# Attribute stacks transposed by DMA, a third PSUM bank for picked rows, and the output finished in 25 chunks inside the loop of a graph layer

### What does this kernel compute?

```python
h = jnp.maximum(_layernorm(x, axis=-1), 0.0)
# inside the layer, with x = h:
w = relu(edge_attr @ W1.T + b1) @ W2.T + b2          # 103125 x 96
msg = w * h[src]
agg = jax.ops.segment_sum(msg, dst, num_segments=3125)
out = x + relu(h @ Ws.T + bs + agg @ Wn.T + bn)
```

### What does the change do?

The stacks are widened to 128 columns and a DMA from SBUF to SBUF on SyncE's queue transposes a whole half (16 tiles) into stackT; the transposes on TensorE and the copies on ScalarE are gone. The PSUM bank that this frees becomes a third bank for picks. The columns of hT are put in the order of the nodes, and x is loaded a second time with nodes laid out by chunks of 125 consecutive rows. In each unit after the first, one chunk is finished inside the loop: ScalarE copies its columns of hT, VectorE those of aggT, TensorE makes two products, VectorE adds x, and ScalarE's queue stores it. One chunk is left for the end. Since this relies on every destination of a chunk having been added by then, VectorE counts blocks whose first destination comes too early for it and adds the count to the flag that leads to the general path behind the loop.

The core of the diff (declarations, the general path and an iota of the chunk limits are left out):

```diff
 PEG = (3, 3)
+BANKS = 3
 SLOTS = 2 * BLOCK
...
 KS = KA + NPARTS
+KP = P
 assert AGGW >= N + WIN and KS <= P and 0 < REST <= HALF and TILES - UNITS * UNIT * BLOCK <= HTILES - PMAX
...
 def peg_bank(k, j):
-    return (j + k * PEG[0]) % 2
+    return (j + k * PEG[0]) % BANKS
 def peg_reuse(k, j):
...
         h_part = sb("h_part", [NP, NC, NPARTS, D], bf16)
-        hT = sb("hT", [D + 2, NC, NP])
+        hT = sb("hT", [D + 2, N])
+        hT_v = hT[0:D, :].rearrange("d (p c) -> d c p", c=NC)
         aggT = sb("aggT", [D, AGGW])
...
         nat_r = sb("nat_r", [P, HTILES, ED])
-        stack = [sb(f"stack{k}", [P, HTILES, KS], bf16) for k in range(2)]
+        stack = [sb(f"stack{k}", [P, HTILES, KP], bf16) for k in range(2)]
+        stackT = [sb(f"stackT{k}", [KP, HTILES, TILE], bf16) for k in range(2)]
         g_sb = [sb(f"gathered{k}", [P, HTILES, D]) for k in range(2)]
-        stackT = [sb(f"stackT{k}", [KS, BLOCK * TILE], bf16) for k in range(2)]
         r_sb = [sb(f"relu{k}", [D + 1, BLOCK * TILE]) for k in range(2)]
...
                 sp.dma_start(idx_sb[k][:, :], src[h]).then_inc(idx_in[k], 16)
+            def transpose(u, k):
+                h = 2 * u + k
+                sp.wait_ge(stack_done, h + 1)
+                sp.nop(nofuse=True)
+                wait_count(sp, l1_done, HALF * (h - 1))
+                sp.nop(nofuse=True)
+                sp.dma_start_transpose(stackT[k][:, :, :], stack[k][:, :, :].rearrange("p t f -> p (t f)")
+                                       ).then_inc(stackT_in[k], 16)
...
                 sp.dma_start(h_v[112:NP, c0:c1], h_sb[112:NP, c0:c1]).then_inc(h_out, 16)
-            with sp.Fori(1, UNITS) as u:
+            sp.dma_start(x_sb[0:112, :], x_rows[0:112, :]).then_inc(row_io, 16)
+            sp.dma_start(x_sb[112:NP, :], x_rows[112:NP, :]).then_inc(row_io, 16)
+            transpose(0, 0)
+            load_half(1, 0)
+            transpose(0, 1)
+            load_half(1, 1)
+            transpose(1, 0)
+            with sp.Fori(2, UNITS) as u:
                 load_half(u, 0)
+                transpose(u - 1, 1)
                 load_half(u, 1)
+                transpose(u, 0)
             load_half(UNITS, 0)
-            with sp.If(flag_on(sp) > 0):
+            transpose(UNITS - 1, 1)
+            transpose(UNITS, 0)
+            flag = flag_on(sp)
+            sp.wait_ge(fin_done, NC)
+            sp.dma_start(out[(NC - 1) * NP:NC * NP, :], fin_sb[:, :]).then_inc(row_io, 16)
+            sp.wait_ge(row_io, 32 + 16 * NC)
+            with sp.If(flag > 0):
                 def load_tile(t):
...
                 act.wait_ge(nat_in[k], 16 * u + 16)
-                wait_count(act, t_done, HALF * (2 * u + k - 1))
+                wait_count(act, stackT_in[k], 16 * u)
                 a.copy(stack[k][:, :, 0:3 * ED].rearrange("p t (n f) -> p t n f", n=3),
...
-            def copy_stack(u, s):
-                b = UNIT * u + s
-                act.wait_ge(t_done, b + 1)
-                wait_count(act, l1_done, b - 1)
-                a.copy(stackT[s % 2][:, :], ps_t[0:KS, 0:BLOCK * TILE]).then_inc(copy_done, 1)
             def relu(u, s):
...
                 a.activation(r_sb[s % 2][0:D, :], ps_l1[s % 2][0:D, :], ACT.Relu).then_inc(relu_done, 1)
+            def own_copy(c):
+                act.wait_ge(l2_done, UNIT * c + FINAL_S)
+                a.copy(own_chunk[:, :], hT[:, bass.ds(c * NP, NP)]).then_inc(own_done, 1)
+            def store(c):
+                act.wait_ge(fin_done, c + 1)
+                act.dma_start(out[bass.ds(c * NP, NP), :], fin_sb[:, :]).then_inc(row_io, 16)
...
                 n = min(4, NC - 4 * i)
-                a.copy(hT[0:D, 4 * i:4 * i + n, :],
+                a.copy(hT_v[:, 4 * i:4 * i + n, :],
                        ps_g[i % 2][0:D, 0:n * NP].rearrange("p (c n) -> p c n", c=n)).then_inc(node_sb, 1)
...
                 k, q = s // HALF, s % HALF
-                if not last or s + 1 < REST:
-                    copy_stack(*((u, s + 1) if s + 1 < UNIT else (u + 1, 0)))
                 early = known(u) and u == 0 and s < HALF
...
                     node_evacuate(2 * s + 1)
+                if s == OWN_S and not (known(u) and u == 0):
+                    own_copy(u - 1)
+                if s == STORE_S and not (known(u) and u == 0):
+                    store(u - 1)
             attr_hi(0, 0)
             attr_mid(0, 0)
-            copy_stack(0, 0)
             for s in range(UNIT):
...
                 last.then_inc(node_ps, 1)
-            def own(q):
-                for c in range(5):
-                    mm(ps_out[q][0:NP, c * D:(c + 1) * D], hT[:, 5 * q + c, :], ws_sb[:, :],
-                       start=(c == 0), stop=False)
-            def transpose(u, s):
-                b = UNIT * u + s
-                if s % HALF == 0:
-                    pe.wait_ge(stack_done, 2 * u + s // HALF + 1)
-                wait_count(pe, copy_done, b)
-                for j in range(BLOCK):
-                    last = nc.tensor.transpose(ps_t[0:KS, j * TILE:(j + 1) * TILE],
-                                               stack[s // HALF][:, (s % HALF) * BLOCK + j, :], ident_b[:, :])
-                last.then_inc(t_done, 1)
+            def final(c):
+                pe.wait_ge(own_done, c + 1)
+                mm(ps_fin, own_chunk[:, :], ws_sb[:, :], start=True, stop=False)
+                pe.wait_ge(chunk_done, c + 1)
+                mm(ps_fin, agg_chunk[:, :], wn_sb[:, :], start=False, stop=True).then_inc(fin_ps, 1)
             def layer1(u, s):
                 b = UNIT * u + s
-                pe.wait_ge(copy_done, b + 1)
+                k, q = s // HALF, s % HALF
+                if q == 0:
+                    pe.wait_ge(stackT_in[k], 16 * u + 16)
                 wait_count(pe, relu_done, b - 1)
-                mm(ps_l1[s % 2][0:D, :], w1_s[:, :], stackT[s % 2][:, :], start=True, stop=True).then_inc(l1_done, 1)
+                mm(ps_l1[s % 2][0:D, :], w1_s[:, :],
+                   stackT[k][0:KS, q * BLOCK:(q + 1) * BLOCK, :].rearrange("k t e -> k (t e)"),
+                   start=True, stop=True).then_inc(l1_done, 1)
             def layer2(u, s, j):
...
                     wait_count(pe, msg_done, b - 1)
+                    if s == FINAL_S - 1 and not (known(u) and u == 0):
+                        final(u - 1)
                 last = mm(ps_l2[s % 2][:, j * D:(j + 1) * D], r_sb[s % 2][:, j * TILE:(j + 1) * TILE],
...
                     node_task(2 * s + 1)
-            transpose(0, 0)
             for s in range(UNIT):
...
                     turn(u, s)
-            pe.wait_ge(own_rows, 1)
             for s in range(REST):
                 turn(UNITS, s, last=True)
-                if s == 0:
-                    pe.wait_ge(evac_done, peg_before(UNITS, 0))
-                    own(0)
-                    own(1)
             for j in range(BLOCK):
                 layer2(UNITS, REST - 1, j)
-            pe.wait_ge(relu_done, BLOCKS)
-            own(2)
             for j in range(BLOCK):
...
                 scatter(UNITS, REST - 1, j)
-            own(3)
-            pe.wait_ge(msg_done, BLOCKS - 1)
-            own(4)
-            with pe.If(flag_on(pe) > 0):
+            flag = flag_on(pe)
+            pe.wait_ge(msg_done, BLOCKS)
+            final(NC - 1)
+            with pe.If(flag > 0):
                 pe.wait_ge(agg_done, BLOCKS)
...
                                  base_b[:, :].unsqueeze(2).broadcast_to([P, BPAD, BLOCK]), ALU.subtract))
+            dve.wait_ge(early_done, 1)
+            v.tensor_tensor(early[:, :], base_b[0:1, 0:BLOCKS], lim[0:1, UNIT - CHUNK_S + 1:UNIT - CHUNK_S + 1 + BLOCKS],
+                            ALU.is_lt).then_inc(early_done, 1)
+            dve.wait_ge(early_done, 2)
+            v.tensor_reduce(n_early[:, :], early[:, :], AX.X, ALU.add).then_inc(early_sum, 1)
             dve.wait_ge(whi_done, 1)
...
                 wait_count(dve, scat_done, b - 1)
+                if s == FINAL_S - 1 and not (known(u) and u == 0):
+                    finish(u - 1)
                 v.tensor_tensor(msg[s % 2][:, :, :],
...
                     picks(nu, nk, q, 1)
+                if s == CHUNK_S + 1 and not (known(u) and u == 0):
+                    dve.wait_ge(chunk_done, u)
                 if adds:
                     aggregate(qu, qs, at)
+                if s == CHUNK_S and not (known(u) and u == 0):
+                    chunk(u - 1)
+            def chunk(c):
+                dve.wait_ge(agg_done, UNIT * c + UNIT + CHUNK_S - 1)
+                dve.wait_ge(l2_done, UNIT * c + FINAL_S)
+                v.tensor_copy(agg_chunk[:, :], aggT[:, bass.ds(c * NP, NP)]).then_inc(chunk_done, 1)
+            def finish(c):
+                dve.wait_ge(fin_ps, c + 1)
+                dve.wait_ge(row_io, 32 + 16 * c)
+                v.scalar_tensor_tensor(fin_sb[:, :], ps_fin, 0.0, x_sb[:, bass.ds(c, 1), :].rearrange("p c f -> p (c f)"),
```

(76 more changed lines are left out.)

4 lines of the change are left out of this document (2 added, 2 removed).

### Where does the old version spend its time?

The page is one execution under the profiler, slowest core; times in us unless marked ns, Lnnn a source line. Parts: engine busy times, 40 slices in busy tenths (PEclk is TensorE's granted clock), DMA queues, the critical chain, the costliest instruction groups (busy, mean ns, idle before and its releaser), DMA issues.

```text
span 884.8 us, 24916 instructions
## 1 busy us (share of the span) xinstructions
PE 838.6 (95%) x8048; PEld 754.7 (85%) x8048; DVE 558.1 (63%) x2235; ACT 315.3 (36%) x530; POOL 645.7 (73%) x674
## 2 busy tenths in 40 slices
PE   0589999999999999999999999999999999999997
PEld 0478888889889898889889889888888888888897
DVE  6666666666666666566666666665666666666651
ACT  3624333333343333333334333333343343333330
POOL 4877777777777777777777777777777777777750
PEclk9889999999999999999999999999999999999997
DMA  5223232232222232232232222222322222322211
GB/s 158 48 54 72 53 67 58 55 69 55 54 70 55 54 71 53 55 69 55 54 70 53 55 69 55 60 64 53 67 58 53 68 56 53 71 53 55 55 33 55
DMA packets 44689, 53.90 MB, mean 61 GB/s; under 512 B 19851, under 2 KB 33254, under 8 KB 44676
## 3 DMA queue, kind: packets, MB, share of 16 engines
q0 software_dynamic: 21088, 32.43, 18.8%
q1 hardware_dynamic: 23588, 21.31, 7.8%
HBM read 51.29 MB, written 2.40 MB: 61 GB/s over the span
## 4 chain that ended last, share of the span: by engine, by line
PE 91%; POOL 3%; issue 2%; DVE 1%; DMA 1%; SPq 0%; DVEq 0%; ACT 0%; POOLq 0%
PE ps_g L519 52%; PE ps_l L492 17%; PE ps_ag L504 10%; PE ps_t L477 5%; PE ps_l L485 5%; POOL gathered L306 3%; PE ps_l L606 1%; DMA x_sb<-x_in 1%; PE ps_g L606 1%; DVE pick L707 1%; DMA h_rows<-h_sb 0%; PE ps_l L468 0%; POOL tmp_n L316 0%; PE ps_g L468 0%; POOL h_sb L320 0%
## 5 line engine op out<-in xcount | busy, mean ns | idle before, releaser
L306 POOL DMA_INDIRECT gathered<-h_rows,idx x659 | 637.3, 967 | 205.2 <-issue 194.4
L519 PE MATMUL ps_g<-h_part,pick 125*128 125x288 bf16 x3675 | 681.6, 286 | 8.0 <-DVE gathered L726 1.8
L519 PEld LDWEIGHTS ps_g<-h_part,pick 125*128 125x128 bf16 x3675 | 353.8, 115 | 42.8 <-DVE gathered L726 18.8
L718 DVE TENSOR_TENSOR msg<-ps_l,gathered 128x384 f32<-128x384 f32 x202 | 112.7, 558 | 293.3 <-PE ps_l L492 288.3
L492 PE MATMUL ps_l<-w_sb,relu 97*128 97x96 f32 x1616 | 287.7, 261 | 0.0
L492 PEld LDWEIGHTS ps_l<-w_sb,relu 97*128 97x128 f32 x1616 | 266.1, 191 | 21.7
L381 ACT COPY stackT<-ps_t 122x512 bf16<-122x512 bf16 x202 | 118.3, 586 | 438.8 <-PE ps_t L477 435.8
L707 DVE TENSOR_SCALAR pick<-srcx 125x384 bf16<-125x384 f16 x1250 | 261.2, 277 | 0.4
L504 PEld LDWEIGHTS ps_ag<-hot,msg 128*96 128x96 f32 x1616 | 228.9, 163 | 20.4 <-issue 0.5
L504 PE MATMUL ps_ag<-hot,msg 128*96 128x32 f32 x1616 | 223.1, 220 | 0.5 <-DVE aggT L746 0.5
L387 ACT ACTIVATE relu<-ps_l 96x512 f32<-96x512 f32 x202 | 120.6, 597 | 3.1 <-PE ps_l L485 3.1
(11 more groups left out here) (73 smaller groups left out, 121.6 us busy)
## 6 DMA issues: line engine op xcount, KB each, us to landing
gathered<-h_rows,idx POOLq DMA_INDIRECT x659, 2.5
srcb<-src_rows SPq DMA_DIRECT2D x50, 187.5 KB
nat<-attr_half SPq DMA_DIRECT2D x51, 136.0 KB
out_rows<-h_sb SPq DMA_DIRECT2D x5, 234.4 KB
idx<-src_half SPq DMA_DIRECT2D x51, 8.0 KB
x_sb<-x_in SPq DMA_DIRECT2D x2, 336.0 KB
h_rows<-h_sb SPq DMA_DIRECT2D x2, 336.0 KB
dst_sb<-dst_tiles SPq DMA_DIRECT2D x1, 408.0 KB, 5.2
```

The lines of the kernel that those rows point to most:

```text
L306: pool.indirect_dma_start(g_sb[k][:, j, :], None, h_dram[:, :], bass.IndirectOffsetOnAxis(ap=idx_sb[k][:, j:j + 1], axis=0)).then_inc(gath ...
L519: last = mm(ps[:, 0:NPARTS * D], pick[k][:, c, at * TILE:(at + 1) * TILE], h_part[:, c].rearrange("p n f -> p (n f)"), start=(c == 0), sto ...
L718: v.tensor_tensor(msg[s % 2][:, :, :], ps_l2[s % 2][:, 0:BLOCK * D].rearrange("p (j f) -> p j f", j=BLOCK), g_sb[k][:, q * BLOCK:(q + 1) * ...
```

### How long did it take before?

| | before |
|---|---|
| time, median of 3 runs | 888.73 us (887.37 to 888.96) |
| profiled execution: time, span | 886.7 us, 884.8 us |
| PE busy | 838.6 us (95%) |
| POOL busy | 645.7 us (73%) |
| DVE busy | 558.1 us (63%) |
| ACT busy | 315.3 us (36%) |
| granted TensorE clock, mean | 0.987 |
| DMA engines' mean busy share, 100 to 200 us | 0.27 |
| an indirect gather, issue to landing, median | 2.5 us |

### What did the forecast say?

GpSimd's 659 gathers were taken to bound the loop; a shorter end gave a span near 867 us, 864 with the loop's 3 us, and times lie 2 to 4 us above: 867 us, 8 times in 10 between 859 and 884.

### What happened to the run time?

Slower: a run takes 3.0% more time than it did.

The changed kernel took 916.97 us (median of 4 runs, 907.32 to 924.07) beside 888.05 us for the kernel before: 1.030 times as long, 95% interval 1.020 to 1.039. In another group it took 921.96 us (5 runs, 914.22 to 923.82), recorded as 1.039 times (1.037 to 1.042), and 1.036 times by the means of all runs. The first ratio leaves out the run of 924.07 us, which had the lowest granted clock (0.965) and counts as one in the slower state.

The account below looks back on a forecast made before the run.

Parts of the forecast that it names:

- the room: Loop, between stack and layer 1: a DMA transpose of 512 KB per half must land within about 5 us of its stack.
- other side: Loop: transposes taking 2 us longer put TensorE 1.5 us per half behind GpSimd, about 940 us; chance of slower 0.10.
- the loop's term: Loop: TensorE's net relief is some 35 to 45 us, but GpSimd lets through at most 5.8 us, say 3 us.
- The chunks in the loop: Loop, on TensorE: 24 added pairs of output products at about 0.5 us each, 12 us in all.
- The end: After the last gather lands at 859.6 us: one chunk, about 3 us, and one store, about 4 us; span near 867.
- The floor: Loop, on GpSimd: 659 unchanged gathers take 831.7 us back to back out of 884.8, so TensorE savings are mostly not time.

### Why was the prediction wrong?

**What made the kernel slower.** Layer 1 waits for the DMA transpose of its half's attribute stack. VectorE completes that stack in the third of the four turns of the half before, when about 4 us are left; the transpose took 5.5 us from issue to landing in the median. TensorE stood 84.7 us in 51 such waits, 14.1 us of it in the first two, and a half of the loop took 17.2 us in the mean instead of 16.5. Three single edits show it, all of them against 916.97 us: with the stack completed one turn earlier the kernel took 871.56 us; with each transpose cut into four DMAs, so that layer 1 waits for a quarter, 869.23 us; with the chunk's products and finish behind the stack instead of ahead of it, 880.03 us. With the stack early the transposes themselves went only 0.5 to 0.6 us sooner, for an index load that waits for gathers then held them in the queue: the gathers had taken the stack's place in the closed path, and GpSimd waited for messages for 5.2 us instead of 42.3.

**The step that failed** is the one about the room: the prediction put it that a transpose must land within about 5 us of its stack, and treated a longer one as an unlikely other side at 940 us with a chance of 0.10. The mechanism was named, its two sizes weren't put beside each other. In the kernel before, layer 1 did come 4.95 us after the stack. Taking the transposes from TensorE shortens its turns from between 4.0 and 4.3 us to 3.8 us, and the room with them: in two halves read from the trace it was 4.1 and 4.4 us, while layer 1 came 5.9 and 5.2 us after the stack. So the loop's term had the wrong sign: forecast 3 us less, measured 34.4 us more. The duration of a transpose was in no row of the kernel before, so a chance of 0.10 had nothing behind it.

**The chunks in the loop** were priced as 0.5 us of TensorE each, 12 us, hidden behind GpSimd's gathers. The size was near: the two products delayed TensorE's next work by 0.41 us. The place was overlooked: they stand ahead of layer 2, and VectorE's finish ahead of the message, and together they make the write that completes the stack 0.75 us later in each of the 24 halves. With products and finish one turn later, behind that write, the 48 halves of the loop fell from 824.3 to 789.9 us. With the stacks transposed on TensorE a half with a chunk was 0.8 us longer than one without, half of it products and half of it TensorE waiting for VectorE to empty a bank, and the kernel took 893.26 us beside 886.34 us for the kernel before: the chunk output alone is no gain either.

**The start** wasn't in the sum at all. Layer 1 of the third half came at 76.1 us instead of 66.2 us, because the second transpose stood in SyncE's queue behind an index load that waits for the first 16 gathers. With the transposes ahead of the index loads the kernel took 904.40 us, and that layer 1 came at 68.8 us.

**The end was right**: from the last layer 1 but one on it shrank by 17.3 us, where the forecast took about 18 us off the span there.

**The floor was right, but it was not reached.** The prediction said that GpSimd's 659 gathers, one every 1.25 us, bound the loop and that relief on TensorE isn't time. In the changed kernel GpSimd made 76 gathers in 100 us, not 80, and waited 42.3 us for messages. With the stack one turn earlier, the chunk's products and finish one turn later and the transposes ahead of the index loads it made 80 again, and the kernel took 866.91 us, where the forecast was 867. Its terms held there too: the last gather started at 854.58 us (forecast 857.06 less 3) and the span ended 10.4 us later (forecast about 10). In that kernel, leaving out 12 of the 25 products of each picked tile (96 us of TensorE's busy time) changed nothing for the better: 870.94 us.

**Traffic is not the cause.** With the DMA transposes issued into a tile that nobody reads, and the stacks transposed on TensorE, the kernel took 893.28 us, and 893.26 us without that traffic; and the version of 866.91 us has the whole traffic beside the old rate of gathers.

**What stays open.** The two parts alone cost 1.1% (DMA transposes, about half of it at the start) and 0.9% (chunks), together 3 to 4%; the chunk ahead of the stack explains that they add to more than their sum, but the transposes also took longer in some halves (4.9 us and 5.7 us from issue to layer 1 in two neighbours), and why isn't shown. Nor is it shown whether the third bank costs anything: in one group the kernel took 921.96 us with it and 913.84 us with two, but in another it had runs of 907.32 and 913.61 us with three.

### What carries over to other kernels?

Before moving work from a full engine to a DMA, follow the closed path that it joins: from the use in one iteration to the write that feeds the next transfer, and back. The room for the DMA is what is left of the period behind that write, in the new and shorter period; if the transfer's duration is in no trace, issue it a turn earlier or cut it so that the first user waits for a piece. A wait that a row shows before an instruction belongs to the releaser that the row names, which here was layer 2 and not the products that the finish reads. A result finished in mid-loop belongs behind the writes that feed such a transfer, and a transfer that others wait for doesn't belong behind one that waits in the same queue.

### What did the runs show of the hardware?

A gap on TensorE sometimes costs twice, here in 3 of the 48 halves of the loop. In the changed kernel TensorE, busy until then, stood for 1.92 us behind a late transpose (144.10 to 146.02 us), and for about 3 us after it came back the granted clock was 0.50 of full speed, the 1.2 GHz level, with TensorE working all that time. The windows view of the changed kernel by the microsecond, columns as above:

```profile
145.00:146.00 1.00, 0.00 (x0) 0.00 (x0) 0.46 (x1) 0.00 (x0) 0.88 (x1) 0.96 0.87 195
146.00:147.00 1.00, 0.98 (x4) 0.90 (x5) 0.00 (x0) 0.21 (x1) 0.81 (x1) 0.50 0.89 128
147.00:148.00 1.00, 1.00 (x7) 0.82 (x5) 0.00 (x0) 1.00 (x2) 0.69 (x2) 0.50 0.41 117
148.00:149.00 1.00, 1.00 (x6) 0.90 (x5) 0.00 (x0) 0.15 (x1) 0.38 (x1) 0.50 0.10 26
149.00:150.00 1.00, 1.00 (x10) 0.92 (x10) 0.16 (x1) 0.00 (x0) 0.00 (x0) 0.83 0.22 49
150.00:151.00 1.00, 1.00 (x14) 0.95 (x12) 0.83 (x3) 0.00 (x0) 0.00 (x0) 1.00 0.00 0
```

Layer 1 behind the gap shows it too: it lasted 0.64 to 0.66 us behind gaps of 1.92, 1.89 and 2.10 us (at 146.02, 692.00 and 832.23 us) and 0.41 or 0.42 us behind the other 45 of the loop. After a longer gap, 2.48 us at 400.5 to 403 us, the clock stayed at 1.00, so the length of the gap alone doesn't decide it. The Trainium skill, "TensorE: Matmul & The Clock Gate", section "Part 1: The HAM clock gate (the "warmup" mystery)", names 1.2 GHz as the level of an idle array and 2.4 GHz as that of a busy one; the trace agrees with the two levels. Three runs of the changed kernel took 907.32, 913.61 and 920.33 us at mean granted clocks of 0.992, 0.979 and 0.975, while the kernel before, which hardly has such gaps, spread over 3.6 us in the same group. That the clock makes the spread isn't shown. In the kernel with 12 of 25 products left out the clock was 0.85 in the loop, which can be part of why it took longer than its full version.

A DMA transpose from SBUF to SBUF of 128 x 2048 bf16 kept SyncE's queue for 2.31 us and landed 5.5 us after its issue (medians, 4.8 to 6.6 us), on 16 DMA engines that were busy for 0.41 of the time between 400 and 500 us. A quarter of it still kept the queue for 1.27 us. If the time grows evenly with the size, these two medians leave 0.9 us of an issue that doesn't shrink (an estimate).
